# Page numbers checked once, and half of the value pages issued by ScalarE

## The edit

SyncE reads and checks all 512 page numbers once, in a loop over the 32 batches that stands behind its first two weight loads, while the encoder runs. Later reads are unchecked. From batch 2 on SyncE reads 8 numbers and issues the first 8 value pages of a batch; ScalarE reads the other 8 numbers at the start of the first or fifth pair of a turn (two batches are a turn), and issues their loads in its own queue after it has copied the output of the pair before. The pages, their place and the semaphores counted are the same.

```diff
-            for n in range(3):
+            for n in range(2):
                 load_weights(n)
-            load_weights(3)
+            def checked_page_numbers(b):
+                nc.values_load_multi_w_load_instructions(table[0:1, ds(NPP * b, NPP)], engines=(SP,), min_val=0, max_val=PAGES - 1)
+
+            sp.wait_ge(s_ids, 32)
+            with sp.Fori(0, B) as b:
+                checked_page_numbers(b)
+
+            for n in range(2, 4):
+                load_weights(n)
...
             def page_numbers(b):
-                return nc.values_load_multi_w_load_instructions(table[0:1, ds(NPP * b, NPP)], engines=(SP,),
-                                                                min_val=0, max_val=PAGES - 1)[1]
+                count = NPP if isinstance(b, int) and b < 2 else NPP // 2
+                return nc.values_load_multi_w_load_instructions(
+                    table[0:1, ds(NPP * b, count)], engines=(SP,), min_val=0, max_val=PAGES - 1,
+                    skip_runtime_bounds_check_because="all of them are checked once while the weights load")[1]
...
-                for n, page in enumerate(numbers):
+                for n, page in enumerate(numbers if isinstance(b, int) and b < 2 else numbers[:NPP // 2]):
...
+            def second_half_numbers(b):
+                return nc.values_load_multi_w_load_instructions(
+                    table[0:1, ds(NPP * b + NPP // 2, NPP // 2)], engines=(mybir.EngineType.Activation,), min_val=0, max_val=PAGES - 1,
+                    skip_runtime_bounds_check_because="SP checks all of them once while the weights load")[1]
+
+            def load_second_half(numbers, par):
+                for n, page in enumerate(numbers, NPP // 2):
+                    act.dma_start(vring[S * (n % BPT):S * (n % BPT) + S, par, n // BPT].rearrange("p l n -> p (l n)"),
+                                  pages[ds(page, 1)].rearrange("a s n -> s (a n)")).then_inc(s_v[par], 16)
+
             def act_turn(i):
                 for j in range(8):
+                    first, last = isinstance(i, int) and i == 0, isinstance(i, int) and i == 15
+                    loads = j == 4 and not last or j == 0 and not first
+                    if loads:
+                        numbers = second_half_numbers(2 * i + (1 if j == 0 else 2))
                     for u in range(2):
...
                     if not (isinstance(i, int) and i == 0 and j == 0):
                         store_output(8 * i + j - 1, (j - 1) % 8)
+                    if loads:
+
+                        load_second_half(numbers, 1 if j == 0 else 0)
```

More of the change, by code:

```diff
@@ L605, in page_row @@
                     table[0:1, ds(NPP * b + n, count)], engines=(mybir.EngineType.Pool,), min_val=0, max_val=PAGES - 1,
-                    skip_runtime_bounds_check_because="SP checks the same numbers before it loads the value pages")[1]
+                    skip_runtime_bounds_check_because="SP checks all of them once while the weights load")[1]
             def copy_page(b, par, n, page=None):
@@ L946, in split_outputs @@
                 act.activation(head_major(o16[:, g % 2, 0], h), landed(g % 2, h), ACT.Copy).then_inc(s_oh, 1)
+            pages = vc16_s.rearrange("(a s) l n -> a s (l n)", s=S)
+            def second_half_numbers(b):
+                return nc.values_load_multi_w_load_instructions(
+                    table[0:1, ds(NPP * b + NPP // 2, NPP // 2)], engines=(mybir.EngineType.Activation,), min_val=0, max_val=PAGES - 1,
+                    skip_runtime_bounds_check_because="SP checks all of them once while the weights load")[1]
+            def load_second_half(numbers, par):
+                for n, page in enumerate(numbers, NPP // 2):
+                    act.dma_start(vring[S * (n % BPT):S * (n % BPT) + S, par, n // BPT].rearrange("p l n -> p (l n)"),
+                                  pages[ds(page, 1)].rearrange("a s n -> s (a n)")).then_inc(s_v[par], 16)
             def act_turn(i):
                 for j in range(8):
+                    first, last = isinstance(i, int) and i == 0, isinstance(i, int) and i == 15
+                    loads = j == 4 and not last or j == 0 and not first
+                    if loads:
+                        numbers = second_half_numbers(2 * i + (1 if j == 0 else 2))
                     for u in range(2):
```

## The computation

```python
x = x + encoder(x)                       # conditioning and a two-way scan
q, k, v = rope(rmsnorm(x @ Wq.T)), rope(rmsnorm(x @ Wk.T)), x @ Wv.T   # 32 query heads, 8 key heads, D = 128
kc = k_cache[block_table].reshape(32, 512, 8, 128)    # block_table (32, 16), numbers 0 to 63
vc = v_cache[block_table].reshape(32, 512, 8, 128)
scores = where(valid, q @ concat(kc, k).T * SCALE, -1e30)
o = softmax(scores) @ concat(vc, v)
x = x + ffn(o @ Wo.T)
```

## The kernel as it stood

| | |
|---|---|
| Time, median of 3 | 1459.25 us |
| The profiled execution's own time | 1455.13 us |
| Its span in the trace | 1453.3 us |
| TensorE busy | 1246.3 us (86%) |
| VectorE busy | 1018.2 us (70%) |
| ScalarE busy | 725.1 us (50%) |
| GpSimd busy | 743.7 us (51%) |
| SyncE's queue in the chain that ended last | 22% of the span |

### Profiler output for the unedited kernel

The page is one execution under the profiler, slowest core; times in us unless marked ns, Lnnn a source line. Parts: engine busy times, 40 slices in busy tenths (PEclk is TensorE's granted clock), DMA queues, the critical chain, the costliest instruction groups (busy, mean ns, idle before and its releaser), DMA issues.

```text
span 1453.3 us, 32905 instructions
## 1 busy us (share of the span) xinstructions
PE 1246.3 (86%) x9582; PEld 801.2 (55%) x9582; DVE 1018.2 (70%) x1872; ACT 725.1 (50%) x1348; POOL 743.7 (51%) x1118
## 2 busy tenths in 40 slices
PE   1773747788899999998899899999999997999995
PEld 0442324244345566666677777777777776444442
DVE  7649687699549799987677777777777775433236
ACT  2235142333344455437677677777777775333123
POOL 4724030355227798877677677777777772000020
PEclk9986758899899999999999999999999999999997
DMA  7100000232775666337677777777676766946001
GB/s 195 39 0 0 0 0 0 70 119 87 233 239 165 175 188 199 112 101 189 187 190 192 193 200 200 191 200 198 187 197 196 198 184 197 316 134 180 1 1 58
DMA packets 152635, 207.53 MB, mean 143 GB/s; under 512 B 16257, under 2 KB 106625, under 8 KB 152322
## 3 DMA queue, kind: packets, MB, share of 16 engines
q1 hardware_dynamic: 133458, 180.86, 44.7%
q10 hardware_dynamic: 19120, 25.96, 5.7%
HBM read 154.33 MB, written 52.43 MB: 142 GB/s over the span
## 4 chain that ended last, share of the span: by engine, by line
PE 42%; SPq 22%; DVE 14%; issue 13%; DMA 3%; ACT 2%; POOL 2%; ACTq 1%; POOLq 1%; DVEq 0%
PE psum L1573 13%; PE psum L1760 12%; SPq L473 11%; SPq L439 6%; SPq L481 3%; PE psum L1681 3%; PE psum L1638 2%; PE psum L1710 2%; DVE cacc L1130 2%; PE psum L1695 2%; PE psum L1459 1%; DMA kring<-k_s 1%; PE psum L1563 1%; PE psum L1478 1%; DVE ab L1232 1%
## 5 line engine op out<-in xcount | busy, mean ns | idle before, releaser
L1321 DVE CUSTOM_DVE_ANT_0 prob<-psum,mask,nrow 128x544 f32<-128x544 f32 x256 | 199.4, 779 | 131.4 <-PE psum L1683 128.0
L645 POOL TENSOR_SCALAR prob<-prob,ri 128x544 f32<-128x544 f32 x256 | 184.8, 722 | 147.1 <-DVE ri L1328 137.9
L1681 PE MATMUL psum<-kring,q 128*128 128x512 f16 x768 | 223.3, 381 | 23.6 <-DMA kring<-k_s 21.4
L921 ACT ACTIVATE phi<-psum 128x512 f16<-128x512 f32 (+1 forms) x256 | 166.3, 650 | 127.8 <-PE psum L1695 127.6
L1573 PE MATMUL psum<-x,w 128*128 128x512 f16 x960 | 227.1, 388 | 1.4 <-DVE vo L1272 1.4
L1710 PE MATMUL psum<-phi,vring 128*128 128x128 f16 x2048 | 206.7, 219 | 15.5 <-DMA vnew<-vn_s 10.0
L1334 DVE TENSOR_TENSOR plo<-psum,phi 128x512 f16<-128x512 f32 (+1 forms) x256 | 193.6, 757 | 13.1 <-ACT phi L921 4.7
L913 ACT ACTIVATE prob<-prob,mx 128x544 f32<-128x544 f32 x256 | 191.7, 749 | 7.6 <-DVE mx L1321 1.1
L610 POOL COPY kring<-KT 128x256 f32 x512 | 189.7, 403 | 11.1 <-issue 3.6
L1710 PE MATMUL psum<-plo,vring 128*128 128x128 f16 x1024 | 184.6, 219 | 0.0
L1710 PEld LDWEIGHTS psum<-phi,vring 128*128 128x128 f16 x2048 | 167.7, 98 | 20.9 <-ACT phi L921 13.4
(11 more groups left out here) (266 smaller groups left out, 2206.6 us busy)
## 6 DMA issues: line engine op xcount, KB each, us to landing
vring<-vc_s SPq DMA_DIRECT2D x512, 128.0 KB, 3.0
q_s<-stage SPq DMA_DIRECT2D x16, 1024.0 KB, 5.7
o_s<-oring SPq DMA_DIRECT2D x32, 512.0 KB, 4.1
q<-q_s SPq DMA_DIRECT2D x31, 512.0 KB, 3.3
oland<-o_s SPq DMA_DIRECT2D x8, 1792.0 KB, 11.9
KT<-in_vc ACTq DMA_DIRECT2D x32, 256.0 KB, 2.9
vc_s<-KT ACTq DMA_DIRECT2D x32, 256.0 KB, 3.2
wland<-in_wqT SPq DMA_DIRECT2D x8, 1024.0 KB, 8.6
```

Of the source, the lines that this page charges most:

```text
L645: pool.tensor_scalar(prob[:, slot, :], prob[:, slot, :], ri[:, slot:slot + 1], PSCALE, ALU.mult, ALU.mult).then_inc(s_pn, 1)
L921: act.activation(phi[:, half, LC * u:LC * u + LC + P * u], turned(u), ACT.Copy).then_inc(s_ph, 1)
L1321: dve.tensor_tensor_reduce(out=prob[:, slot, :], in0=score(k), in1=mask[:, k // 8 % 2, :], scale=nrow[:, k // 8 % 2, group(k):group(k) + 1 ...
L1681: pe.matmul(s[:, 0:LC].rearrange("p (a c) -> p a c", c=S), lhsT=q, rhs=kring16[:, par, 0:NPP, l, S * g:S * g + S], start=m == 0, stop=m == 2)
```

## On the chip

Run time went up by 2.0%.

The changed kernel takes 1486.74 us (median of 4 runs, 1484.10 to 1489.59) against 1456.76 us for the kernel before (median of 4 runs, the three above and one more); the ratio is 1.0203, 95% interval 1.0165 to 1.0241. That it is slower is clear; whether by more than 2% is not. Its profiled execution took 1486.73 us with a span of 1485.0 us, against 1453.3 us.

A forecast was written before the change was run, and what follows sets the result against it. The prediction took SyncE's queue to bound the attention, TensorE next; at most 1.05 us a round gained, less 0.7 to 1 us lost to ScalarE's burst, was put at 9 us net, giving 1450 us, range 1425 to 1482.

The forecast's parts named there:

- SyncE bounds the attention, and the change takes that limit away: In the attention, SyncE's queue sets the round at 17.45 us; the change leaves it some 10 us, bounding nothing.
- The check of all 512 numbers hides in the encoder: The check costs SyncE 166 us, but while its queue waits for the first split weights at about 260 us; counted nothing.
- At most 33 us are to be had from SyncE's limit: In the attention, TensorE running without a gap would give back at most 31 rounds x 1.05 us = 33 us.
- The two pairs of lead absorb most of the burst, with 0.7 to 1 us lost in a round: ScalarE's burst delays the next `phi`; two pairs of lead absorb most for TensorE, an estimated 0.7 to 1 us lost.
- The size of the delay of `phi`, some 3 us: On ScalarE, the burst of eight issues was to delay the next `phi` by some 3 us.
- The net of the sum: Over the attention's rounds, gain less burst loss was put at about 0.2 to 0.4 us a round, 9 us in all.
- The way to the other side that I named: ScalarE's reads and issues do not overlap activations, its round becomes 18.3 us, time 1485 us; slower by over 0.5%: 0.30.
- The terms I had: ScalarE's round: 12.6 us busy, eight issues of 0.5 us and 1 us of reads, about 17.6 us unless issues overlap activations.

## Looking back

### Why the prediction was wrong

The forecast was 1450 us, a small gain, with 1425 to 1482 us as the range; the kernel took 1486.74 us. The main cause of the loss is the single burst of eight transfer issues in ScalarE's in-order queue. It keeps every activation behind it waiting for 4.1 us, the next `phi` comes 3.25 us late, and TensorE, which overwrites the bank of transposed probabilities only after VectorE has made `plo` from it, loses 2.1 us in each round (the work of one batch) of 18.4 us. With the same eight issues behind three pairs (3, 3 and 2) the kernel took 1411.12 us; with only four in the burst 1420.16 us; with twelve 1583.85 us; with all sixteen pages back on SyncE and the checks still made once 1413.88 us.

- **SyncE bounds the attention, and the change takes that limit away: right.** Its queue fell from 22% to 1% of the chain of waits, and it waited 306.2 us for ScalarE's copies into `oring`.
- **The check of all 512 numbers hides in the encoder: right.** SyncE still had a wait of up to 52.7 us for the first split weights behind it, and with the checks put back into each batch and the issues left on ScalarE the kernel took 1488.49 us, as slow as the changed one.
- **At most 33 us are to be had from SyncE's limit: the direction right, the size too small.** I took one round of 17.45 us for SyncE's and 16.4 us for TensorE's, and got a gap of 1.05 us. Over 30 rounds SyncE's mean was 17.74 us, and TensorE without a gap takes 16.27 us: 30 x 1.47 = 44 us, and 1461.61 - 1413.88 = 48 us were measured with all pages on SyncE and the checks made once. TensorE's busy time, read from a stretch with gaps in it, is above what it needs without them.
- **The two pairs of lead absorb most of the burst, with 0.7 to 1 us lost in a round: this is the step that failed.** The size of the delay of `phi`, some 3 us, was right. But only the exponentials run two pairs ahead. In an undisturbed pair of the changed kernel `plo` ends at 960.93 + 0.69 = 961.62 us and TensorE overwrites its bank at 963.62 us: `phi` has a lead of 2.0 us and no more. A delay of 3.25 us breaks it by 1.3 us, which is the wait that the trace shows (36.0 us in 28 waits). The burst of four, 2.3 us long, makes `phi` only some 1.3 us late and costs 0.14 us a round; twelve lengthen the direct wait to 3.3 us. The net of the sum was off by itself, too: 1.05 less 0.7 to 1 us is 0.05 to 0.35 us a round, not 0.2 to 0.4. With 2.1 us lost instead, the sign turns.
- **A second way back to TensorE was left out.** VectorE has `plo`, the next masked scores and the reciprocals in one order. So the late `phi` also holds up the reciprocal, GpSimd's normalising and `pnew` (its copy of the probabilities of the new keys), which TensorE transposes next: that started at 970.97 us, 0.6 us later than it would have right behind the scores ahead of it. With the direct wait of 1.3 us that makes 1.9 of the 2.1 us.
- **The clock was left out.** Of the 30 rounds 24 take 18.4 us in the mean. Five take 20.1 to 20.2 us, each at a mean granted clock of 0.92; the one from 1055.66 to 1075.75 us took 20.09 us, while its neighbour took 18.40 us at 1.00. They cost about 9 us in all. A sixth long round (19.52 us, early in the attention) ran at 1.00 and cost 1 us by a longer wait. So the sum for the loss is 30 x (18.40 - 16.27) + 10 = 74 us against a gain of 44 us: 30 us slower, and 1486.74 - 1456.76 = 30 us were measured.
- **The way to the other side that I named had the wrong reason.** I let it come from ScalarE's whole work filling its round (18.3 us, 1485 us). The number is near the result by luck. No activation ran during the burst, as it said, but ScalarE still idled 0.8 us before the `phi` of the later pairs, and the spread issues, the same work, cost nothing. Spread, they ran partly beside running activations: 12.4 us of activations and 4.1 us of issues are more than the round of 16.27 us, and ScalarE still idled in it. The terms I had gave 17.6 us, so the 18.3 us were not their sum either. What counts is how long the queue is shut at once against the lead of what stands behind.

The Trainium skill, "DMA: Bandwidth & Descriptors", section "Issuing engines are not separate DMA queues", says that transfers started by several engines run on the same 16 DMA engines, and that starting them from more engines saves only sequencer time. The runs agree as far as they go: with all sixteen pages on SyncE a page took 3.1 us to land, and with eight of them on ScalarE, spread, 3.7 and 3.8 us. The kernel's times (1413.88 and 1411.12 us) cannot tell, as TensorE had no gap in either.

### What to carry to other kernels

A transfer issue is not free on an engine that computes: here it takes about 0.5 us of an in-order queue. What a burst costs depends on how far the delay that it makes exceeds the lead of the first instruction behind it (here 2.0 us), not on the engine's idle share. Read that lead from the trace as the time between the end of what the late instruction feeds and the start of its user, for each consumer, and follow the order of the engines between, too. Then cut the burst to fit, or first ask whether the work can leave the path altogether: here making the checks once was the whole gain, and moving the issues added nothing to it.

### What the runs showed of the hardware that was not expected

The runtime check of register reads is a large part of their price: 16 checked reads took 5.2 us of SyncE's queue, 16 unchecked ones 2.1 us.

TensorE's granted clock fell although it never stood still for long. Three rounds of the changed kernel, in its windows:

```profile
1037.26:1055.66 18.40, 16.73 (x199) 13.27 (x197) 13.09 (x34) 12.37 (x28) 12.72 (x29) 1.00 0.68 185
1055.66:1075.75 20.09, 18.33 (x199) 14.82 (x197) 13.14 (x34) 12.34 (x28) 12.61 (x29) 0.92 0.63 170
1075.75:1095.97 20.22, 18.38 (x199) 14.86 (x197) 13.20 (x34) 12.50 (x28) 12.73 (x29) 0.92 0.59 169
```

The work is the same, and so are the gaps in the second (1.30 us for `plo`, 0.46 us for `pnew`) and in a round at the full clock (1.18 and 0.46 us); a mean of 0.92 means that part of the round ran at the lower of the two levels, 1.2 GHz instead of 2.4. With twelve issues in the burst and waits of 3.3 us the mean over 600 us was 0.89, and every one of the 30 rounds was at 0.92 or 0.85; without a gap it was 1.00 over 450 us. Which rounds of the changed kernel are hit the runs do not explain.

When both queues issue at once a page takes longer to land (median 5.5 us on SyncE's queue, 4.0 us on ScalarE's, against 3.0 us before). With the checks kept in each batch, where SyncE issued its eight pages after ScalarE's burst, it was 2.7 and 3.5 us. In neither did an engine wait for a value page from 680 to 1200 us.
